# Attention passes: three score banks, one output accumulator, and another order of a step and of the transfers

### What is the reference?

```python
def attention(x, Wq, bq, Wk, bk, Wv, bv, Wo, bo, rope):   # H=16 heads of 8
    heads = lambda t: t.reshape(B, S, 16, 8).transpose(0, 2, 1, 3)
    q, k, v = heads(x @ Wq + bq), heads(x @ Wk + bk), heads(x @ Wv + bv)
    if rope: q, k = _rope(q), _rope(k)                     # second attention only
    a = softmax(einsum('bhqd,bhkd->bhqk', q, k) * 8 ** -0.5)
    return einsum('bhqk,bhkd->bhqd', a, v).transpose(0, 2, 1, 3).reshape(B, S, 128) @ Wo + bo

x = x + attention(layernorm(x), ..., rope=False)
x = x + local_stack(layernorm(x))          # 6 layers of local attention and feed-forward
x = x + attention(layernorm(x), ..., rope=True)
x = x + gated_mix(layernorm(x))
```

### What was edited?

The two PSUM banks of transposed scores become three and the two output accumulators become one. A score waits for the exponential three tiles back. In a step, the fourth score is issued behind the second pair for the maxima. Some extra work moves by a step; in the rotated pass (`rope`) the projection moves from step 4 to 5, the maxima's rows from step 9 to 8, the last three splits are all put in step 9 (they were in 9, 10 and 11), and SyncE issues the rows of the first half ahead of the heads' write and loads.

```diff
-        st = [ctx.enter_context(nc.psum_tensor(f"{name}_st{i}", [D, T], F32)) for i in range(2)]
-        op = [ctx.enter_context(nc.psum_tensor(f"{name}_o{i}", [D, T], F32)) for i in range(2)]
+        st = [ctx.enter_context(nc.psum_tensor(f"{name}_st{i}", [D, T], F32)) for i in range(3)]
+        op = ctx.enter_context(nc.psum_tensor(f"{name}_o", [D, T], F32))
...
+        QK_STEP, ROWS_STEP = (4, 9) if rope is None else (5, 8)
...
                 if e is not None:
                     load_rows(1, 1 - par)
+                if m is not None and rope is not None:
+                    load_rows(0, par)
                 if s is not None:
                     sp.wait_ge(qk_split, seen.next(qk_split))
...
                     load_heads(0, 1 - par)
-                if m is not None:
+                if m is not None and rope is None:
                     load_rows(0, par)
...
-                    nc.scalar.activation(pt[n % 2][:, r, :], st[r % 2][:], ACT.Exp, scale=SC).then_inc(exp_done, 1)
+                    nc.scalar.activation(pt[n % 2][:, r, :], st[(4 * n + r + par) % 3][:], ACT.Exp, scale=SC).then_inc(exp_done, 1)
...
-                    nc.scalar.activation(oe[:], op[g % 2][:], ACT.Copy).then_inc(oe_ready, 1)
+                    nc.scalar.activation(oe[:], op[:], ACT.Copy).then_inc(oe_ready, 1)
...
-                    if n == 1 and m is not None:
+                    if n == (2 if rope is None else 1) and m is not None:
                         nc.scalar.activation(xs[:], xn[:, m, :], ACT.Copy).then_inc(xs_ready, 1)
-                    if n == 2 and f is not None:
+                    if n == 3 and f is not None:
                         act.wait_ge(of_ps, seen.next(of_ps))
...
-                    if n == 4 and s is not None:
+                    if n == QK_STEP and s is not None:
                         act.wait_ge(proj_ready, seen.next(proj_ready))
...
-                    if n == 9 and m is not None:
+                    if n == ROWS_STEP and m is not None:
                         rows_copy(e is not None)
...
-                split_slots = (4, 5, 6, 7, 8) if rope is None else (8, 8, 9, 10, 11)
+                split_slots = (4, 5, 6, 7, 8) if rope is None else (8, 8, 9, 9, 9)
...
                 def scores(n, r):
 
                     k, h, kt = 4 * n + r, 4 * (n // 4) + r, n % 4
-                    if k - 1 + before > 0:
-                        pe.wait_ge(exp_done, k - 1 + before)
-                    nc.tensor.matmul(st[r % 2][:], ks[1 - par][0:ROWS, h, 128 * kt:128 * kt + 128], qs[1 - par][0:ROWS, h, :],
+                    if k >= 3:
+                        pe.wait_ge(exp_done, k - 2 + before)
+                    elif before:
+                        pe.wait_ge(exp_done, before - (2 - k if par else (1, 0, 2)[k]))
+                    nc.tensor.matmul(st[(k + par) % 3][:], ks[1 - par][0:ROWS, h, 128 * kt:128 * kt + 128], qs[1 - par][0:ROWS, h, :],
                                      start=True, stop=True).then_inc(st_ready, 1)
...
-                        last = nc.tensor.matmul(op[(n // 4) % 2][32 * r:32 * r + 32, :], vt[buf][:, n % 4, 4 * (n // 4) + r, :],
+                        last = nc.tensor.matmul(op[32 * r:32 * r + 32, :], vt[buf][:, n % 4, 4 * (n // 4) + r, :],
...
+                    if m is not None:
+                        maxima(n, 1)
                     if e is not None:
                         scores(n, 3)
                         if n % 8 == 7:
                             pe.drain().then_inc(qs_used[n // 8], 1)
-                    if m is not None:
-                        maxima(n, 1)
```

More of the change, by code:

```diff
@@ L391, in exponentials, with output_copy @@
                         act.wait_ge(pv_done, n - 1 + before)
-                    nc.scalar.activation(pt[n % 2][:, r, :], st[r % 2][:], ACT.Exp, scale=SC).then_inc(exp_done, 1)
-                def output_copy(count, g):
+                    nc.scalar.activation(pt[n % 2][:, r, :], st[(4 * n + r + par) % 3][:], ACT.Exp, scale=SC).then_inc(exp_done, 1)
+                def output_copy(count):
                     act.wait_ge(pv_done, count)
-                    nc.scalar.activation(oe[:], op[g % 2][:], ACT.Copy).then_inc(oe_ready, 1)
+                    nc.scalar.activation(oe[:], op[:], ACT.Copy).then_inc(oe_ready, 1)
                 def rows_copy(wait):
@@ L427, in unit @@
                         if n in (4, 8, 12):
-                            output_copy(before + n, n // 4 - 1)
+                            output_copy(before + n)
                     if f is not None and n == 0:
-                        output_copy(2, 3)
+                        output_copy(2)
                 seen.next(pv_done, before + (H - 2 if e is not None else 0))
@@ L484, in unit @@
                         normalise(3)
-                    if m is not None and n == 2:
+                    if m is not None and n == 3:
                         v.wait_ge(v_ready, seen.next(v_ready))
@@ L489, in unit @@
                                                 ALU.add).then_inc(pair_dve[1], 1)
-                    if f is not None and n == 3:
+                    if f is not None and n == 4:
                         v.wait_ge(wo_ready, seen.next(wo_ready))
@@ L596, in unit @@
                         transposed_output()
-                    if n == 2 and m is not None:
+                    if n == 3 and m is not None:
                         pe.wait_ge(xs_ready, seen.next(xs_ready))
@@ L603, in unit @@
                         last.then_inc(v_ready, 1)
-                    if n == 3 and f is not None:
+                    if n == 4 and f is not None:
                         if m is None:
```

### What does the profiler show before the change?

One profiled execution on the slowest core, in us unless ns is written; L12 is line 12 of the kernel. 1 busy time (PEld: TensorE's weight loads), 2 busy tenths in 40 slices (PEclk: granted clock), 3 DMA queues, 4 the chain that ended last, 5 costly groups with the idle time before them and its releaser, 6 DMA issues. The chain is left out here.

```text
span 5062.8 us, 116700 instructions
## 1 busy us (share of the span) xinstructions
PE 4541.4 (90%) x46192; PEld 2647.6 (52%) x46384; DVE 3537.5 (70%) x3746; ACT 2333.5 (46%) x3418; POOL 2442.6 (48%) x3467
## 2 busy tenths in 40 slices
PE   5999869999999999999999999999999995588786
PEld 1222246666666666666666666666666663122222
DVE  5777357777787777777777787778777773466553
ACT  0666624444444444444444444444444441155564
POOL 1111036665666666666666666666566650112110
PEclk6999979999999999999999999999999996699998
DMA  2222022222222222222322222222222221221210
GB/s 60 52 52 52 11 85 59 63 56 65 68 60 57 56 71 68 57 58 58 78 55 59 62 70 64 58 62 58 59 58 62 54 59 35 51 47 31 51 27 19
DMA packets 181061, 281.67 MB, mean 56 GB/s; under 512 B 58032, under 2 KB 79792, under 8 KB 174896
## 3 DMA queue, kind: packets, MB, share of 16 engines
q1 hardware_dynamic: 180880, 279.24, 23.3%
HBM read 61.70 MB, written 17.56 MB: 16 GB/s over the span
## 5 line engine op out<-in xcount | busy, mean ns | idle before, releaser
L953 DVE SCALAR_TENSOR_TENSOR l_t<-l_r,l_qkvec,l_tab 128x1024 f32<-128x1024 f32 x768 | 933.1, 1274 | 30.8 <-ACT l_sq L866 29.2
L474 DVE TENSOR_REDUCE a_nmax<-a_pair 128x2 f32<-128x1024 f32 x512 | 612.1, 1221 | 370.7 <-PE a_pair L554 368.5
L392 ACT ACTIVATE a_pt<-a_st 128x512 f32<-128x512 f32 x1024 | 579.8, 597 | 333.4 <-PE a_st L538 323.1
L538 PE MATMUL a_st<-a_qs,a_ks 75*128 75x512 bf16 x1024 | 389.6, 395 | 147.6 <-ACT a_pt L392 76.9
L904 ACT ACTIVATE l_p<-l_p 128x1024 f32<-128x1024 f32 x192 | 203.1, 1058 | 646.5 <-DVE l_p L1010 646.5
L800 POOL TENSOR_TENSOR l_ntmp<-l_seed 128x32 f32<-128x32 f32 (+1 forms) x480 | 111.5, 232 | 791.9 <-ACT l_seed L855 773.1
L1202 PE MATMUL l_r<-l_pbd,l_va 128*64 128x160 f32 (+1 forms) x6144 | 446.7, 299 | 49.7 <-DMA l_pbd<-l_pt 49.7
L827 POOL TENSOR_TENSOR l_u<-l_t 128x512 f32<-128x512 f32 x384 | 491.0, 1279 | 0.0
L828 POOL TENSOR_TENSOR l_u<-l_t 128x512 f32<-128x512 f32 x384 | 490.7, 1278 | 0.0
L833 POOL TENSOR_TENSOR l_p<-l_p,l_srec 128x1024 f32<-128x1024 f32 x192 | 365.3, 1903 | 225.0 <-DVE l_srec L1031 183.7
L1112 PE MATMUL l_r<-xs,l_wqkv 128*128 (+1 forms) x768 | 429.8, 671 | 42.4 <-DVEq L930 23.5
(11 more groups left out here) (184 smaller groups left out, 7690.8 us busy)
## 6 DMA issues: line engine op xcount, KB each, us to landing
l_kbd<-l_kn SPq DMA_DIRECT2D x1536, 64.0 KB, 2.0
l_pbd<-l_pt SPq DMA_DIRECT2D x1344, 64.0 KB, 2.0
a_ks<-a_scr SPq DMA_DIRECT2D x96, 192.0 KB
a_qs<-a_scr SPq DMA_DIRECT2D x288, 64.0 KB
a_scr<-a_parts SPq DMA_DIRECT2D x48, 256.0 KB, 2.5
l_pbd<-l_pt SPq DMA_DIRECT2D x192, 56.0 KB, 2.0
l_wqkv<-in_wqkv SPq DMA_DIRECT2D x6, 1536.0 KB, 6.6
l_wo<-in_wo SPq DMA_DIRECT2D x6, 512.0 KB, 3.8
```

The source lines that it names most:

```text
L392: nc.scalar.activation(pt[n % 2][:, r, :], st[r % 2][:], ACT.Exp, scale=SC).then_inc(exp_done, 1)
L474: nc.vector.tensor_reduce(out=nmax[:, n, 2 * i:2 * i + 2], in_=pair[i][:], op=ALU.max, axis=AX.X, negate=True).then_inc(pair_dve[i], 1)
L538: nc.tensor.matmul(st[r % 2][:], ks[1 - par][0:ROWS, h, 128 * kt:128 * kt + 128], qs[1 - par][0:ROWS, h, :], start=True, stop=True).then_i ...
L953: last = nc.vector.scalar_tensor_tensor(out=t[a][:, 2 * half:2 * half + 2, :], in0=R[a][:, half, :].unsqueeze(1).to_broadcast([D, 2, T]), ...
```

### What were the times without the change?

| | |
|---|---|
| time, three runs | 5064.42, 5079.4, 5089.51 us; median 5079.4 |
| profiled execution | 5064.58 us, span 5062.8 us, mean granted TensorE clock 0.934 |
| busy, whole span | PE 4541.4 us (90%), DVE 3537.5 (70%), ACT 2333.5 (46%), POOL 2442.6 (48%) |
| 200 to 500 us (first attention) | PE busy 87.43 to 91.30 of each 100 us, ACT 65.48 to 69.22 over 200 to 600 |
| 4400 to 4900 us (second attention) | PE busy 79.39 to 84.60 of each 100 us, ACT 53.15 to 59.41 |
| reduction for the maxima (L474) | 256 in each pass, 1221 ns each |
| exponential (L392) | 512 in each pass, 597 ns each |

### What was predicted before the run?

TensorE was taken to issue almost without a gap in full units, with neither ScalarE nor VectorE setting an ordinary step. Terms 24 + 10 + 28 = 62 us, partly overlapping, gave 55 us less: 5024 us, range 4988 to 5056.

### Faster or slower?

The changed kernel takes 4951.6 us (median of four runs, 4948.2 to 4963.9) against 5071.9 us before (four runs, 5059.7 to 5089.5).

What follows compares the result with a forecast made beforehand.

Steps and rivals of the forecast that it cites:

- the steps: Both attention passes: a third score bank gives back about 0.21 us in eight steps of each of 14 units, 24 us.
- the unit without maxima: The unit of each pass with exponentials but no maxima should gain about 5 us, 10 us in all.
- the transfers: Rotated pass: rows sent ahead of the heads cut the wait, 4 us in each of seven units, 28 us.
- moves work without adding any: Steps of the attention passes: the fourth score tile issued behind the maxima was claimed to add no work; no time booked.
- the packed splits: Rotated pass: splits finish sooner, but packing them was expected to cost about 1 us.
- the last arrival: Rotated pass: with rows ahead, heads arrive last, still near 4625, with 2 to 3 us of wait remaining.
- The way named as the strongest to the other side: Rotated pass: heads arrive later by 8 us a unit than the rows did, giving about 5111 us; slower had 0.04.

### Why was the prediction right about the sign and wrong about the size and the cause?

**The main cause.** The change makes the kernel 120 us faster (5071.9 to 4951.6 us), and both attention passes pay. A pass runs in units of 16 steps, 0 to 15. VectorE's splits cut a batch row's queries and keys into bf16 parts, the heads' write sends these to DRAM, and the rows are the maxima, which go through DRAM too; the period of a unit is the time from one heads' write to the next. In the first pass the third score bank does most: with the banks and the one accumulator alone that pass went from 586.0 to 549.7 us, of 543.4 with everything. In the rotated pass (675.2 to 601.3 us) the shorter steps count in full only because the last splits, packed into step 9, send the heads to DRAM earlier, so that the next unit no longer stands and then starts at half clock: with the splits alone spread over steps 9, 10 and 11 again the changed kernel took 5023.6 us and the pass 677.3 us.

By pass, the terms of the forecast come to 17 us for the first attention (12 for the steps, 5 for the unit without maxima) and 45 for the rotated one (the same, and 28 for the transfers). Measured were 42.6 and 73.9 us.

**The steps: the mechanism was right, the term was mis-sized.** The prediction gave the bank 0.21 us in eight of the sixteen steps of a unit, and nothing in the steps with a split or with the output copy, as VectorE or the copy would hold those: 1.7 us a unit, 24 us in all. (The count was a little low by its own rule: step 5 of the first attention and step 9 of the rotated pass have both a split and the output's copy, and the rotated pass has its splits in only four steps. With nine and ten steps the sum is 28 us.) The ordinary step did go from 3.05 to 2.84 us, 0.21. But the period of a unit in the first attention fell by 3.7 us with the banks alone and by 4.7 with the whole change.

Step by step, in the full units of the first attention with the banks alone: seven steps gain 0.21 to 0.25 us each, and two lose as much. Steps 2, 5 and 10 gain 0.65 us each at a granted clock of 1.00 (5.51 to 4.86, 4.98 to 4.31 and 3.53 to 2.88 us); step 5 has a split, and was put at nothing. Besides, in the kernel before step 5 ran at a granted clock of 0.74 to 0.76 in three of the six units that have a split and took 6.4 to 6.6 us there, which no unit does with the third bank. What was passed over is the wait of the scores in steps in which ScalarE has extra work to do. In the trace before, such a step shows the second score standing behind its exponential:

```profile
339.70 0.68 ACT L421 ACTIVATE a_qk<-a_pair,a_bqk 128x512 f32<-128x512 f32 x1
...
341.14 0.39 PE L538 MATMUL a_st<-a_qs,a_ks 75*128 75x512 bf16 x1 [1.20 <-ACT a_pt L392]
```

Such waits add up on the page of the profile: scores idle 147.6 us over the whole span before, 76.9 of them behind exponentials, and 46.2 us after, 25.9 behind exponentials.

```profile
L538 PE MATMUL a_st<-a_qs,a_ks 75*128 75x512 bf16 x1024 | 389.6, 395 | 147.6 <-ACT a_pt L392 76.9
```

```profile
L543 PE MATMUL a_st<-a_qs,a_ks 75*128 75x512 bf16 x1024 | 320.6, 388 | 46.2 <-ACT a_pt L395 25.9
```

**The units without maxima were under-estimated too.** The prediction gave 5 us a pass. With no maxima to fill the gap, two scores in such a step wait for exponentials. Timeline before (588.05 to 590.94, a step of 2.89 us) and after (560.50 to 562.89, 2.39 us):

```profile
588.05 1.06 PE L545 MATMUL a_o<-a_pt,a_vt 128*32 128x512 f32 x8
589.05 0.60 PE L538 MATMUL a_st<-a_qs,a_ks 75*128 75x512 bf16 x2
...
590.13 0.88 PE L538 MATMUL a_st<-a_qs,a_ks 75*128 75x512 bf16 x2 [0.47 <-ACT a_pt L392]
590.94 1.06 PE L545 MATMUL a_o<-a_pt,a_vt 128*32 128x512 f32 x8
```

```profile
560.50 1.06 PE L550 MATMUL a_o<-a_pt,a_vt 128*32 128x512 f32 x8
561.49 0.82 PE L543 MATMUL a_st<-a_qs,a_ks 75*128 75x512 bf16 x3
...
562.57 0.39 PE L543 MATMUL a_st<-a_qs,a_ks 75*128 75x512 bf16 x1 [0.26 <-ACT a_pt L395]
562.89 1.06 PE L550 MATMUL a_o<-a_pt,a_vt 128*32 128x512 f32 x8
```

Half a microsecond in each of 16 steps is 8 us a pass, 16 us instead of 10 in all. The whole tail of a pass, from its last heads' write to its last output update, lost 14.2 us in the first attention and 16.6 us in the rotated one.

**The fourth tile behind the maxima "moves work without adding any": true only with the third bank.** By itself, with two banks, it made the kernel 64 us slower. On top of the banks the period of a unit changed by 0.4 us, which is not clear of the 0.5 us by which traces of the same code differ.

**The transfers: the wait went as forecast, but the wrong edit got the credit.** The prediction put 28 us on sending the rows ahead of the heads. It said that the packed splits finish sooner, but booked them as a cost of about 1 us a unit. The schedule of the rotated pass put alone into the kernel before did give 34.2 us in that pass, near the 28. The heads did become the last arrival, and what is left of the wait is small (2.8 us over six units, where 2 to 3 us a unit were expected). But in the changed kernel the order of the rows is worth 2.9 us a unit: with it alone undone the rotated period was 68.7 instead of 65.8 us. The packing is worth 11.3 us a unit: with it alone undone the period was 77.1 us. Nor is the new order a gain without the packing: the kernel with only the banks and the later fourth tile, which has the old order and spread splits (and projection and rows in their old steps), stood at 74.0 us. The stall of 2.77 us in front of the maxima is there with the splits packed or spread. That the packing would on balance cost is, beside the sum of the steps, the step of the prediction that failed.

**Why so small an edit moves so much.** In the rotated pass the heads' write, the loads and the next unit's first scores form a ring: with the splits spread the first score of a unit came 18.8 to 20.0 us behind the heads' write in all seven waits for the heads, so an earlier write lets the next unit start earlier by as much, as long as the scores wait. Packing moves the write 5.8 us earlier (10.31 to 4.48 us behind the stall). The second part is the clock. With the splits spread, scores that had stood 8.28 and 8.79 us were followed by 8 us at a granted clock of 0.50, which is 1.2 GHz; in the changed kernel, behind waits of 1.21 and 1.62 us, it stayed at 1.00, 2.4 GHz. The same work, from a unit's first score to the end of the stall, took 47.51 us (4519.79 to 4567.30) with the splits spread and 42.58 us (4556.97 to 4599.55) in the changed kernel: 4.9 us. Together that is 10.7 us, read in one unit of each kernel. Over the five units of the period, 10.4 of the 11.3 us lie between a unit's first score and its heads' write (57.5 against 47.0 us), and 0.9 between that write and the next first score. The prediction priced the wait and left out what follows it. The Trainium skill, "TensorE: Matmul & The Clock Gate", section "HAM oscillation — how this bites in real kernels", says that a wait for a transfer can send TensorE back to the lower clock, so that each tile behind such a wait begins slowly again. The trace agrees: 0.50 behind the long waits.

**Why the two halves give more together.** By the traces the rotated pass gained 18.9 us with the banks and the later fourth tile alone, 34.2 us with its own schedule alone, and 73.9 us with everything. With the banks and the tile alone, the rows still came late and the period stayed at 74.0 us, near the 75.0 of before; with the schedule alone, the wait for the rows was gone and the old steps set 69.6 us; with both, 65.8 us. That the longer of ring and steps sets the period fits the four periods, but it is a reading, and the ring holds most of a unit's steps itself, so that shorter steps should have shortened it too. The traces show what ate that gain: before, the 8 us behind the waits of five full units had a granted clock of 0.67 to 0.72, and from first score to heads' write such a unit took 55.2 to 55.7 us. With the banks and the tile four of the five had 0.50 and took 55.2 to 55.7 us as well; the one at 0.74 took 52.7. Why the clock came back later there isn't shown. The moves to steps 5 and 8 were not tried one by one, nor was the accumulator priced by itself.

The way named as the strongest to the other side, heads later by 8 us a unit because they stand behind the rows and the packed splits hold VectorE, didn't come: the rows' write to DRAM was confirmed after 1.7 us, and the heads' write still waited for the last split then. It was the spread splits that made the first score wait 8 us for the heads.

### What carries over to other kernels?

Where a matmul and its reader share two banks, count the waits of every kind of step, also of those in which the reader has other work; here the quiet step showed 0.21 us, and three others gave back 0.65 each. Where a unit waits for a transfer that the unit before it started, look for the last instruction ahead of that transfer: moving it earlier shortens the period as long as the wait is there, and saved the slow restart of TensorE here as well (5.8 and 4.9 us in a unit). Undo the parts of such a change one at a time, since the part that looks like the cure may carry a quarter of what its neighbour does (2.9 against 11.3 us a unit here).

### What did the runs show of the hardware that was not expected?

The length of the slow stretch behind a wait differs between like waits: in the kernel that had only the banks and the later fourth tile, the 8 us behind waits of 7.37 and 8.34 us had granted clocks of 0.50 and 0.74:

```profile
4503.60:4511.60 8.00, 7.99 (x24) 2.54 (x25) 3.13 (x3) 4.00 (x8) 0.00 (x0) 0.50 0.63 107
4579.00:4587.00 8.00, 7.89 (x36) 2.29 (x37) 4.04 (x5) 4.24 (x8) 0.00 (x0) 0.74 0.62 115
```

VectorE and GpSimd slow each other down. With the rows in step 8, GpSimd splits the rows while VectorE makes the first two splits. Timeline of the changed kernel:

```profile
4594.62 1.15 POOL L360 TENSOR_TENSOR a_rleft<-a_rows,a_rparts 8x512 f32<-8x512 f32 x1
4594.87 1.46 DVE L470 CAST a_parts<-a_qk 128x1024 bf16<-128x1024 f32 x1
...
4596.35 1.51 DVE L472 TENSOR_TENSOR a_left<-a_qk,a_parts 128x1024 f32<-128x1024 f32 x1
4596.86 2.01 POOL L360 TENSOR_TENSOR a_rleft<-a_rleft,a_rparts 8x512 f32<-8x512 f32 x1
...
4601.33 0.68 DVE L470 CAST a_parts<-a_left 128x1024 bf16<-128x1024 f32 x1
4602.05 1.22 DVE L472 TENSOR_TENSOR a_left<-a_left,a_parts 128x1024 f32<-128x1024 f32 x1
```

The cast takes 1.46 us beside GpSimd and 0.68 us alone, the subtraction 1.51 and 1.22, and GpSimd's second subtraction of eight rows, beside VectorE's, 2.01 us instead of 1.15; its first one, under way when the cast began, took 1.15. The cast of the very same tile took 0.68 us in every rotated unit of the kernel before, where GpSimd stood still beside it. The Trainium skill, "GPSIMD Engine Reference", section "1. Specifications", says that GpSimd shares its SBUF interfaces with VectorE and contends with some kinds of VectorE instructions. The trace agrees, with 1.46 against 0.68 us.
